# The same steps in another order on every engine, with other movers for the transposed probability tiles

## The edit

Three things are other data; no instruction's code is touched. `TABLE` lists the same steps in another order. `DELAY` has other values for most kinds of steps on TensorE, ScalarE, VectorE and GpSimd; SyncE's order is that of `TABLE`. The letters of `MOVERS` change: for the tiles of layers 1 and 3, VectorE moves 41 in place of 37 and ScalarE 87 in place of 91; for the eight tiles of layer 0, VectorE moves 2 in place of 4. `EDGES` says who makes the edge mask of a head, and `LEAKS` who applies the leaky ReLU of layer 0; one letter of `LEAKS` goes from `a` to `d`, and `EDGES` changes for `v = 5` only. Core of the diff, with the part of `TABLE` around the end of layer 2 for the first graph and its last lines:

```diff
 TABLE = """
...
-sc:3.26 pc:4.7 tr:3.21 sc:3.27 sc:3.28 pv:3.1 tr:3.22 sc:3.29 z2:4 tr:3.23 elu:4.0 elu:4.1 tr:3.24 tr:3.25 elu2:4.0
-tr:3.26 elu2:4.1 rb:3.0 stats:6 maskt:1.1 no:3.0 sc:3.30 sc:3.31 tr:3.27 tr:3.28 pv:3.2 ri:3.1 norm:6 tr:3.29
-tr:3.30 ht:6.0 tr:3.31 ht:6.1 qk:6.0.0 qk:6.0.1 pv:3.3 rb:3.1 no:3.1 y:3.0 sc:6.0 sc:6.1 y:3.1 lk:0.3 stats:5 sc:6.2
...
+sc:3.27 sc:3.28 pv:3.1 tr:3.22 sc:3.29 z2:4 tr:3.23 sc:3.30 tr:3.24 elu:4.0 elu:4.1 tr:3.25 rb:3.0 elu2:4.0 tr:3.26
+elu2:4.1 maskt:1.1 no:3.0 sc:3.31 stats:6 tr:3.27 tr:3.28 tr:3.29 pv:3.2 lk:1.1 tr:3.30 norm:6 ri:3.1 ht:6.0 tr:3.31
+ht:6.1 qk:6.0.0 pv:3.3 qk:6.0.1 lk:0.0 rb:3.1 no:3.1 y:3.0 sc:6.0 sc:6.1 sc:6.2 y:3.1 lk:0.1 tr:6.0 sc:6.3 stats:5
...
-sc:7.31 tr:7.26 ri:7.1 ga:7.0 tr:7.27 tr:7.28 tr:7.29 lk:1.3 rb:7.1 pv:7.2 cn:7.0 tr:7.30 tr:7.31 nh:7.0 pv:7.3
-ch:7.0 gate:7.0 nh:7.1 ga:7.1 ch:7.1 gate:7.1
+gate:6.1 sc:7.27 sc:7.28 tr:7.22 tr:7.23 lk:0.2 tr:7.24 tr:7.25 no:7.0 sc:7.29 sc:7.30 sc:7.31 tr:7.26 lk:0.3 ga:7.0
+ri:7.1 tr:7.27 tr:7.28 cn:7.0 tr:7.29 rb:7.1 pv:7.2 nh:7.0 tr:7.30 tr:7.31 pv:7.3 ch:7.0 gate:7.0 nh:7.1 ch:7.1
+ga:7.1 gate:7.1
 """

 MOVERS = {
-    0: "aada",
-    1: "dadd",
-    2: "aaaadaaadaaaaddddaadadadaaadaaad",
-    3: "aaaaaadaaadaaaaaadaaaaaaaaaaaada",
-    6: "aaddaaaadddaaadaaaaaaaaaadddadda",
-    7: "daaaaadaaadddaddaaaddaaaaaddaaaa",
+    0: "aaaa",
+    1: "aadd",
+    2: "adaaaaddaaaadadaddadaaddaaaddada",
+    3: "aaaadaaddadddaaaaaaaaaaaaaaaaaaa",
+    6: "aaaddddaddaaaaaaaaaaaaaaaaddadda",
+    7: "adaaaddaaaadadadaaddadadaaaaadda",
 }

-EDGES = {4: "ddaaddad", 5: "adadddda"}
+EDGES = {4: "ddaaddad", 5: "dadaddad"}

-LEAKS = {0: "addd", 1: "addd"}
+LEAKS = {0: "dddd", 1: "addd"}

 DELAY = {
-    "pe": {"ad": 15, "bc": -2, "bias": -1, "ch": 3, "cn": -1, "cols": 3, "e": -1, "elu": 15, "elu2": 8, "ga": 2,
-            "gate": 4, "lk": 2, "mask": 12, "ms": 3, "nh": -1, "no": 4, "norm": 15, "pc": -1, "pv": 4, "pv0": -1,
...
+    "pe": {"ad": -3, "bc": -2, "bias": 15, "ch": 5, "cn": 2, "cols": 1, "e": 7, "elu": 13, "elu2": -2, "ga": 3,
+            "gate": 5, "mask": 5, "maskt": 6, "ms": 4, "nh": 13, "no": 8, "norm": 10, "pc": -1, "pv": 4, "pv0":
...
```

More of the change, by code:

```diff
@@ L65 @@
 TABLE = """
[L66 to L80, removed]
@@ L81 @@
-bc:4.5 pc:4.3 lk:0.2 sc:3.22 bc:4.6 maskt:1.0 pc:4.4 bc:4.7 pc:4.5 tr:3.19 sc:3.23 sc:3.24 pc:4.6 tr:3.20 sc:3.25
-sc:3.26 pc:4.7 tr:3.21 sc:3.27 sc:3.28 pv:3.1 tr:3.22 sc:3.29 z2:4 tr:3.23 elu:4.0 elu:4.1 tr:3.24 tr:3.25 elu2:4.0
-tr:3.26 elu2:4.1 rb:3.0 stats:6 maskt:1.1 no:3.0 sc:3.30 sc:3.31 tr:3.27 tr:3.28 pv:3.2 ri:3.1 norm:6 tr:3.29
-tr:3.30 ht:6.0 tr:3.31 ht:6.1 qk:6.0.0 qk:6.0.1 pv:3.3 rb:3.1 no:3.1 y:3.0 sc:6.0 sc:6.1 y:3.1 lk:0.3 stats:5 sc:6.2
-tr:6.0 sc:6.3 vp:6.0 tr:6.1 norm:5 sc:6.4 tr:6.2 sc:6.5 ht:5.0 ht:5.1 sc:6.6 sc:6.7 rows:5 sc:6.8 vp:5.0 cols:5
@@ L86 @@
[L86 to L95, removed]
@@ L96 @@
-sc:7.20 pv:7.0 tr:7.14 tr:7.15 sc:7.21 sc:7.22 tr:7.16 tr:7.17 rb:7.0 sc:7.23 gate:6.1 tr:7.18 tr:7.19 sc:7.24
-tr:7.20 tr:7.21 sc:7.25 sc:7.26 sc:7.27 tr:7.22 pv:7.1 tr:7.23 sc:7.28 no:7.0 tr:7.24 tr:7.25 sc:7.29 sc:7.30
-sc:7.31 tr:7.26 ri:7.1 ga:7.0 tr:7.27 tr:7.28 tr:7.29 lk:1.3 rb:7.1 pv:7.2 cn:7.0 tr:7.30 tr:7.31 nh:7.0 pv:7.3
-ch:7.0 gate:7.0 nh:7.1 ga:7.1 ch:7.1 gate:7.1
+w0:0 stats:0 ht:0.0 ht:0.1 s2:0 norm:0 v0:0.0 mask:0.0 v0:0.1 stats:1 e:0.0 v0:0.2 ht:1.0 mask:1.0 mask:0.1 norm:1
+v0:0.3 e:0.1 e:0.2 ht:1.1 tr:0.0 s2:1 e:0.3 pv0:0.0 tr:0.1 lk:1.0 v0:1.0 v0:1.1 mask:1.1 e:1.0 e:1.1 tr:0.2 pv0:0.1
@@ new lines @@
+tr:0.3 v0:1.2 elu:0.0 pv0:0.2 e:1.2 pv0:0.3 tr:1.0 v0:1.3 elu2:0.0 elu:0.1 tr:1.1 pv0:1.0 elu2:0.1 tr:1.2 ad:0 e:1.3
+stats:2 pv0:1.1 pv0:1.2 ht:2.0 norm:2 ht:2.1 qk:2.0.0 qk:2.0.1 tr:1.3 elu:1.0 pv0:1.3 elu:1.1 vp:2.0 elu2:1.0 sc:2.0
+elu2:1.1 sc:2.1 vp:2.1 sc:2.2 sc:2.3 stats:3 tr:2.0 qk:2.1.0 sc:2.4 sc:2.5 tr:2.1 tr:2.2 sc:2.6 qk:2.1.1 sc:2.7
+tr:2.3 tr:2.4 sc:2.8 sc:2.9 tr:2.5 sc:2.10 wa:0 tr:2.6 maskt:0.0 sc:2.11 tr:2.7 sc:2.12 tr:2.8 sc:2.13 pv:2.0
+sc:2.14 tr:2.9 tr:2.10 sc:2.15 tr:2.11 sc:2.16 norm:3 tr:2.12 sc:2.17 sc:2.18 tr:2.13 bias:0 ht:3.0 ht:3.1 tr:2.14
@@ new lines @@
+sc:2.19 ri:2.0 tr:2.15 sc:2.20 sc:2.21 tr:2.16 qk:3.0.0 tr:2.17 sc:2.22 sc:2.23 sc:2.24 tr:2.18 tr:2.19 qk:3.0.1
+tr:2.20 sc:2.25 sc:2.26 tr:2.21 rb:2.0 sc:2.27 pv:2.1 sc:2.28 tr:2.22 tr:2.23 no:2.0 tr:2.24 sc:3.0 tr:2.25 sc:2.29
+tr:2.26 sc:2.30 sc:2.31 pv:2.2 tr:2.27 sc:3.1 tr:2.28 tr:2.29 ri:2.1 tr:2.30 sc:3.2 rb:2.1 tr:2.31 pv:2.3 sc:3.3
+tr:3.0 sc:3.4 sc:3.5 tr:3.1 no:2.1 sc:3.6 tr:3.2 sc:3.7 y:2.0 y:2.1 qk:3.1.0 tr:3.3 tr:3.4 qk:3.1.1 tr:3.5 stats:4
+norm:4 tr:3.6 sc:3.8 sc:3.9 ht:4.0 sc:3.10 tr:3.7 ht:4.1 sc:3.11 rows:4 sc:3.12 vp:4.0 tr:3.8 sc:3.13 cols:4 sc:3.14
@@ new lines @@
+vp:4.1 xp:4 tr:3.9 sc:3.15 xa:4.0 tr:3.10 xa:4.1 vp:3.0 xa:4.2 tr:3.11 xb:4.0 xb:4.1 xa:4.3 xb:4.2 tr:3.12 vp:3.1
+tr:3.13 maskt:0.1 xb:4.3 maskt:1.0 pv:3.0 sc:3.16 tr:3.14 sc:3.17 sc:3.18 tr:3.15 ms:4.0 bc:4.0 tr:3.16 bc:4.1
+ms:4.1 bc:4.2 ri:3.0 ms:4.2 ms:4.3 tr:3.17 pc:4.0 bc:4.3 sc:3.19 sc:3.20 bc:4.4 pc:4.1 pc:4.2 tr:3.18 bc:4.5 pc:4.3
+bc:4.6 sc:3.21 pc:4.4 bc:4.7 pc:4.5 tr:3.19 tr:3.20 sc:3.22 pc:4.6 tr:3.21 sc:3.23 sc:3.24 sc:3.25 pc:4.7 sc:3.26
+sc:3.27 sc:3.28 pv:3.1 tr:3.22 sc:3.29 z2:4 tr:3.23 sc:3.30 tr:3.24 elu:4.0 elu:4.1 tr:3.25 rb:3.0 elu2:4.0 tr:3.26
@@ new lines @@
+elu2:4.1 maskt:1.1 no:3.0 sc:3.31 stats:6 tr:3.27 tr:3.28 tr:3.29 pv:3.2 lk:1.1 tr:3.30 norm:6 ri:3.1 ht:6.0 tr:3.31
+ht:6.1 qk:6.0.0 pv:3.3 qk:6.0.1 lk:0.0 rb:3.1 no:3.1 y:3.0 sc:6.0 sc:6.1 sc:6.2 y:3.1 lk:0.1 tr:6.0 sc:6.3 stats:5
+tr:6.1 sc:6.4 tr:6.2 vp:6.0 norm:5 sc:6.5 sc:6.6 tr:6.3 sc:6.7 ht:5.0 ht:5.1 tr:6.4 sc:6.8 rows:5 vp:5.0 tr:6.5
+sc:6.9 cols:5 sc:6.10 vp:5.1 sc:6.11 sc:6.12 tr:6.6 xp:5 xa:5.0 tr:6.7 xa:5.1 xa:5.2 xa:5.3 vp:6.1 xb:5.0 xb:5.1
+xb:5.2 xb:5.3 tr:6.8 sc:6.13 tr:6.9 qk:6.1.0 sc:6.14 pv:6.0 qk:6.1.1 sc:6.15 bc:5.0 tr:6.10 tr:6.11 ms:5.0 ms:5.1
@@ new lines @@
+bc:5.1 ms:5.2 ms:5.3 bc:5.2 ri:6.0 pc:5.0 bc:5.3 sc:6.16 pc:5.1 bc:5.4 pc:5.2 tr:6.12 bc:5.5 pc:5.3 bc:5.6 sc:6.17
+pc:5.4 tr:6.13 sc:6.18 bc:5.7 pc:5.5 pc:5.6 tr:6.14 sc:6.19 sc:6.20 tr:6.15 sc:6.21 pc:5.7 sc:6.22 tr:6.16 sc:6.23
+sc:6.24 tr:6.17 sc:6.25 lk:1.2 z2:5 pv:6.1 tr:6.18 elu:5.0 elu:5.1 rb:6.0 elu2:5.0 elu2:5.1 stats:7 tr:6.19 tr:6.20
+tr:6.21 sc:6.26 tr:6.22 sc:6.27 tr:6.23 norm:7 tr:6.24 tr:6.25 sc:6.28 sc:6.29 sc:6.30 tr:6.26 ht:7.0 ht:7.1 tr:6.27
+no:6.0 sc:6.31 qk:7.0.0 qk:7.0.1 tr:6.28 tr:6.29 lk:1.3 vp:7.0 pv:6.2 tr:6.30 vp:7.1 sc:7.0 sc:7.1 ri:6.1 sc:7.2
@@ new lines @@
+cn:6.0 tr:6.31 sc:7.3 sc:7.4 tr:7.0 tr:7.1 qk:7.1.0 sc:7.5 sc:7.6 tr:7.2 sc:7.7 tr:7.3 qk:7.1.1 sc:7.8 tr:7.4 sc:7.9
+rb:6.1 tr:7.5 pv:6.3 sc:7.10 sc:7.11 tr:7.6 no:6.1 sc:7.12 tr:7.7 tr:7.8 cn:6.1 sc:7.13 tr:7.9 sc:7.14 tr:7.10
+gate:6.0 sc:7.15 sc:7.16 ri:7.0 tr:7.11 sc:7.17 sc:7.18 tr:7.12 tr:7.13 sc:7.19 rb:7.0 pv:7.0 tr:7.14 sc:7.20
+tr:7.15 sc:7.21 sc:7.22 tr:7.16 tr:7.17 sc:7.23 sc:7.24 pv:7.1 sc:7.25 tr:7.18 tr:7.19 tr:7.20 tr:7.21 sc:7.26
+gate:6.1 sc:7.27 sc:7.28 tr:7.22 tr:7.23 lk:0.2 tr:7.24 tr:7.25 no:7.0 sc:7.29 sc:7.30 sc:7.31 tr:7.26 lk:0.3 ga:7.0
```

## What the kernel has to compute

```python
h = jnp.maximum(_layernorm(x), 0.0)
x = x + elu(softmax(where(adj, leaky_relu(s1 + s2.T, 0.1), -1e9)) @ (h @ w))          # layer 0, one head
h = jnp.maximum(_layernorm(x), 0.0)
x = x + relu(heads(softmax(where(adj, q @ k.T / sqrt(32), -inf)) @ v)) @ Wo           # layer 1, 8 heads
h = jnp.maximum(_layernorm(x), 0.0)
x = x + elu(softmax(where(adj, leaky_relu(s_i + s_j, 0.2), -inf)) @ (h @ W))          # layer 2, 8 heads
h = jnp.maximum(_layernorm(x), 0.0)
c = heads(softmax(where(adj, q @ k.T / sqrt(32), -inf)) @ v)                          # layer 3, 8 heads
gate = sigmoid(concat([c, h]) @ Wg.T + bg)
x = x + gate * h + (1 - gate) * c
```

## The kernel as it stood

| | before |
|---|---|
| time, median of 3 runs | 313.97 us (313.88 to 316.15) |
| the profiled execution: its time, the span of its slowest core | 313.81 us, 312.1 us |
| TensorE matmul busy | 294.4 us, 94% |
| TensorE weight load busy (beside matmuls) | 227.9 us, 73% |
| VectorE busy | 249.2 us, 80% |
| ScalarE busy | 224.2 us, 72% |
| GpSimd busy | 60.3 us, 19% |
| granted TensorE clock, share of full speed, by core | 0.997 to 1.000 |

### One profiled run, no edit

One profiled execution on the slowest core, in us unless ns is written; L12 is line 12 of the kernel. 1 busy time (PEld: TensorE's weight loads), 2 busy tenths in 40 slices (PEclk: granted clock), 3 DMA queues, 4 the chain that ended last, 5 costly groups with the idle time before them and its releaser, 6 DMA issues.

```text
span 312.1 us, 7564 instructions; the slowest of 8 cores (311.0 to 312.1 us)
## 1 busy us (share of the span) xinstructions
PE 294.4 (94%) x2700; PEld 227.9 (73%) x2700; DVE 249.2 (80%) x640; ACT 224.2 (72%) x533; POOL 60.3 (19%) x112
## 2 busy tenths in 40 slices
PE   7999998999999999999979889999987999999994
PEld 7777757667777687889755758589865667778763
DVE  2699767999986966989994697799899678895834
ACT  1287453999997789966975289984798669777740
POOL 1300100240000124347610014606741000000000
PEclk9999999999999999999999999999999999999999
DMA  6990006263350272000000800072000262701101
GB/s 156 316 295 10 0 1 153 52 134 70 84 122 2 59 154 59 2 2 7 2 0 7 194 3 1 2 159 48 4 2 1 56 148 47 158 0 35 36 2 67
DMA packets 14938, 20.68 MB, mean 66 GB/s; under 512 B 2355, under 2 KB 7734, under 8 KB 14902
## 3 DMA queue, kind: packets, MB, share of 16 engines
q1 hardware_dynamic: 14902, 20.20, 26.6%
HBM read 6.56 MB, written 1.05 MB: 24 GB/s over the span
## 4 chain that ended last, share of the span: by engine, by line
PE 75%; DVE 7%; ACT 5%; issue 5%; POOL 5%; SPq 2%; DMA 1%; DVEq 0%; POOLq 0%; ACTq 0%
PE ptrans L1147 14%; PE pmisc L1110 8%; PE pscore L1140 7%; PE pout L1175 6%; PE pmisc L1155 5%; PE ptrans L1254 4%; PE pmisc L1102 4%; PE pmisc L1235 4%; PE pout L1019 3%; PE pmisc L1071 3%; PE pscore L1226 2%; PE pmisc L1226 2%; PE pmisc L1084 2%; PE pmisc L1189 2%; PE pscore L1243 2%
## 5 line engine op out<-in xcount | busy, mean ns | idle before, releaser
L715 ACT ACTIVATE probs<-probs,shift 128x512 f32<-128x512 f32 x128 | 91.5, 720 | 13.4 <-DVE shift L858 13.4
L858 DVE CUSTOM_DVE_ANT_0 probs<-pscore,mask 128x512 f32<-128x512 f32 x128 | 83.6, 685 | 11.9 <-issue 6.7
L1147 PE MATMUL ptrans<-ident,probs 128*128 128x128 f32 x544 | 77.8, 274 | 6.2 <-ACT probs_t L724 4.2
L1147 PEld LDWEIGHTS ptrans<-ident,probs 128*128 128x128 f32 x544 | 63.3, 141 | 24.1 <-issue 10.7
L724 ACT ACTIVATE probs_t<-ptrans 128x512 f32<-128x512 f32 x91 | 52.1, 592 | 9.2 <-PE ptrans L1147 8.4
L1140 PE MATMUL pscore<-stack 96*128 96x512 f32 x128 | 52.5, 463 | 1.0 <-DVE shift L858 0.7
L434 DVE COPY probs_t<-ptrans 128x512 f32<-128x512 f32 x37 | 25.0, 686 | 9.1 <-PE ptrans L1147 9.1
L549 POOL TENSOR_TENSOR rstd<-vare,power 128x4 f32<-128x4 f32 x8 | 8.4, 1048 | 123.8 <-DVE vare L807 123.8
L1175 PE MATMUL pout<-probs_t,val 128*32 128x256 f32 x480 | 29.0, 382 | 0.2 <-DVE ot L886 0.2
L938 DVE SCALAR_TENSOR_TENSOR edges<-pscore,steep_sj,edge_t 128x512 bf16<-128x512 f32 x40 | 26.9, 742 | 0.9 <-PE pscore L1243 0.8
L1254 PEld LDWEIGHTS ptrans<-part,edges 128*128 128x128 bf16 x768 | 24.7, 97 | 1.7 <-issue 1.6
(11 more groups left out here) (147 smaller groups left out, 472.8 us busy)
## 6 DMA issues: line engine op xcount, KB each, us to landing
stack<-split SPq DMA_DIRECT2D x96, 128.0 KB, 2.4
probs_t<-in_adj SPq DMA_DIRECT2D x4, 512.0 KB, 9.5
x<-in_x SPq DMA_DIRECT2D x4, 256.0 KB, 5.0
result<-hn SPq DMA_DIRECT2D x3, 256.0 KB, 2.2
w_v<-in_wv SPq DMA_DIRECT2D x2, 256.0 KB, 8.9
w_qk<-in_wg SPq DMA_DIRECT2D x1, 512.0 KB, 4.9
ot<-in_w0t SPq DMA_DIRECT2D x1, 256.0 KB, 3.8
w_s<-in_w SPq DMA_DIRECT2D x1, 256.0 KB, 5.6
```

Of the source, the lines that this page charges most:

```text
L715: sc.activation(buf[:, :], buf[:, :], ACT.Exp, scale=-1.0, bias=shift[g][:, step[2]:step[2] + 1], accum_out=sums[g][:, b, t, head:head + 1 ...
L858: vec.tensor_tensor_reduce(out=probs[turn(step, SCORES) % RING][:, :], in0=pscore[turn(step, SCORE_BANKS) % 3][:, :], in1=mask[g][:, t, :] ...
L1147: last = nc.tensor.transpose(dst[:, P * c:P * c + P], src[:, P * c:P * c + P], ident[:, :])
```

## On the chip

New time over old: 1.0051, so slower.

The changed kernel takes 316.48 us (median of 18 runs, 315.43 us the lowest) against 314.22 us for the kernel before (18 runs). The ratio is 1.0051 with a 95% interval of 1.0033 to 1.0069: half a per cent slower, outside what the measurement leaves open. One of the 18 executions took 336.35 us with the cores of one die at a clearly lower clock; executions of that kind are left out of every ratio and every count of cores here. The profiled execution took 316.96 us, and its cores have spans from 312.2 to 315.2 us, where those of before lay within 311.0 and 312.1 us. So two things are new: the cores are slower, and they differ.

The account below looks back on a forecast made before the run. TensorE was taken to bound the kernel, its matmuls busy 294.4 of 312.1 us. From 314.0 us, 1.1 us won in the gaps at the ends of layer 2 gave 312.9 us, between 308.0 and 318.4 us 8 times in 10.

Parts of the forecast that it names:

- what lies on the path are the ends of layer 2: Ends of layer 2: TensorE waits for VectorE's closing and next layer norm, 4.4 us of gaps in three 5 us stretches.
- a quarter of their 4.4 us won: Gaps at the ends of layer 2: the new table moves them more than closes them, winning 1.1 us.
- an order can only fill gaps or widen them: TensorE, whole kernel: no matmul is removed, so reordering affects only the 17.7 us of the span free of matmuls.
- the movers shift little: Tile moves of layers 0, 1 and 3: VectorE about 1.4 us more, ScalarE about 1.2 us less, sum unchanged.
- the tail stays: Everything behind 303.83 us, up to the last 0.42 us on VectorE: same order on TensorE, same length as before.
- The strongest way to the other side: Both ends of layer 2: VectorE starves TensorE longer, twice the 4.4 us in place of once, giving 318.4 us.

## Looking back

### Why the prediction was wrong

It forecast 312.9 us, a small gain; the kernel takes 316.48 us against 314.22, a ratio of 1.0051 (1.0033 to 1.0069). That is inside its range of 308.0 to 318.4 us, but on the other side.

The main cause: the new order asks for score tiles before their operands are stacked. After each pair of projections SyncE needs twelve DMA issues of 0.64 us, three to a head, to stack the operands of the next score tiles. The new order moved an early tile forward at three places, and TensorE waited there for 2.8 us on a core with a full clock and for 1.8 to 2.6 us on the other seven, against 0 to 0.4 us for all stacked tiles before. With those three places put back towards the old order, four tokens of the table and nothing else, the kernel took 314.84 us, a ratio of 0.9999 (0.9976 to 1.0022): nothing is left of the loss that can be measured. A wait is not its price, though: cores that kept their clock became 0.8 us shorter by it on average, not 2 us. This is the rule in the Trainium skill, "DMA: Bandwidth & Descriptors", Rules for kernel authors: issue the DMA early, compute, and wait on its semaphore late. The trace agrees: the waits at the three places are gone on seven cores and 0.46 us on the eighth once other steps stand in front of the tile, five at the first place, one at the second and two at the third.

The step that failed is the claim that what lies on the path are the ends of layer 2, with a quarter of their 4.4 us won. It priced only the idle time that the old kernel had, and put the waits that the new order could open at nothing. They are 1.8 to 2.8 us a core. That an order can only fill gaps or widen them was right; that it might open others was left out, and the diff had them: the first score tile behind a `qk` pair (`sc:3.0`) at four score tiles' distance where it was eight, and `sc:6.2` in front of `y:3.1`.

The quarter won is not there either. The prediction also named the wrong engine for these gaps: it had TensorE wait for the closing of layer 2 and the next layer norm on VectorE, while on core 0 of the kernel before ScalarE's tile moves ended the idle times of 0.53 and 1.08 us at the first end and of 0.24, 0.56 and 1.03 us at the second, and VectorE ended 0.22 and 0.67 us. TensorE's waits for ScalarE's moves sum to 4.3 us after, 4.2 us before. They have another shape: at the first end of layer 2, 0.53 and 1.08 us became one of 1.54 us, because ScalarE takes both exponentials and a score tile in a row before the move that TensorE needs.

That the movers shift little, 1.4 us for VectorE and 1.2 us for ScalarE, and give the sum nothing, was right for the busy times and wrong as a way of reasoning. The new letters in the old order took 328.58 us, 4.5% more. In the changed kernel's trace TensorE's waits for moves by VectorE are in no core's list, so they do no such harm there; what they cost in it was not measured by itself.

That the tail stays was right: 6.10 us from the last gate products to the end, before and after.

The strongest way to the other side had the right sign and the wrong place: VectorE starving TensorE at the ends of layer 2, 318.4 us. TensorE's idle time there did not double; it is 1.86 us where it was 1.61 at the first end, and 2.5 us where it was 2.8 at the second.

Two things had no place in the prediction. First the clock. In the traced execution seven of eight cores of the changed kernel ran part of an end of layer 2 at a lowered clock, 0.66 in one stretch of 5 us, none before; over all its executions 87 of 136 cores have a mean granted clock of 0.995 or less, against 4 of 184 for the kernel before. It is not needed for the loss. Among the cores that kept their clock, the changed kernel's have a mean span of 312.3 us against 311.7 us before, and 311.5 us with the three places put back; and with them put back 48 of 96 cores still lost their clock, while the kernel as a whole was no slower than before. But it very likely adds to the loss. The cores that lost it took 313.3 us, and the slowest core was one of them in all 17 executions counted. With the longest idle times at the ends of layer 2 split in two, no core lost its clock in ten executions and the kernel took 315.48 us, a ratio of 1.0030 (1.0005 to 1.0054); as the interval overlaps that of the changed kernel, this points to a share of the clock and does not prove it. With 28 spare transposes in the idle time nearly every core kept its clock too and the kernel took 316.29 us, a ratio of 1.0058, but its cores took 313.7 us, 1.4 us more than those of the changed kernel with the clock kept, so that run may hide a gain behind its own cost. How the loss divides between the two stays open.

The two can hide one another. The seven cores of the changed kernel that had lost clock by the end of layer 2 did not wait at the third place, while core 0 kept its clock and waited 1.03 us: the core with one drop has a span of 312.2 us, core 0 without one 312.5 us. That they come late and so find the tile ready is not shown, as four of the eight cores with split idle times kept their clock and did not wait there either.

Second the start. The statistics of layer 1 begin between 33.9 and 37.0 us on the cores of the changed kernel, where all eight began between 34.8 and 35.6 us before. That was read from one execution each and is not shown to belong to the new order: in the old order with joined idle times, which is the same up to there, they begin between 34.6 and 37.3 us.

### What to carry to other kernels

For a new order, look first at every consumer of a DMA and count the work between the issue and the consumer, old against new; two early tiles with waits of 0.8 to 1.4 us on every core, and a third on one core, stood behind the loss here: with these tiles asked for later it was gone. A cause that shows in the trace, here a lowered clock, is not yet the cause of the difference: take it away and see whether the time follows, and see on which cores, as what takes it away can cost as much as it wins. Tables that are chosen together (who moves a tile, and when each engine gets to it) are to be changed and judged together.

### What the hardware showed that was not expected

The granted clock of TensorE fell to its lower level, 1.2 GHz, behind single idle times of 1.3 to 2.2 us in a stream that was busy on both sides. It is not a matter of the idle time alone. Behind the same 2.2 us one core lost its clock and another did not. By the mean clock of all cores counted, with longest idle times at the ends of layer 2 of 1.54 and 1.3 us 87 of 136 cores lost it in the changed kernel, and 48 of 96 with the stacked tiles asked for later; with 1.8 and 2.2 us, in the old order with the idle times joined, 56 of 64 did; with no more than 1.1 us at a time 4 of 184 did in the kernel before and none of 80 in the changed kernel with its idle times split. And a single idle time of 1.77 us behind the ends of layer 2, a wait for a stacked tile, left the clock at 1.00 on core 0 of the kernel with split idle times. What else decides it stays open. The Trainium skill, "TensorE: Matmul & The Clock Gate", What's actually happening, has the clock at one of two levels set by how busy the engine was. The trace agrees on the two: on core 1 of the changed kernel the clock was 1.00 up to the first end of layer 2 and 0.50 between 160.0 and 162.5 us, behind an idle 1.54 us.

One drop took 1.7 us of full clock (0.66 over 5 us is 0.34 x 5.00 = 1.7 us). Between the cores of the changed kernel that lost it and those that kept it, the spans differ by 1.0 us on average.
